# Two requests moved on SyncE's queue: the second batch's context and the expert weights of a gated cross-attention layer

## The chip, the cores and the metric

The kernel runs on one core of a Trainium2 chip. Its engines are TensorE (PE in the profile; its weight loads are PEld), VectorE (DVE), ScalarE (ACT), GpSimd (POOL) and SyncE (SP, which here only issues transfers). The metric is the device time of one launch in microseconds, lower is better. Several executions are timed, and one more is recorded by the profiler.

## The reference

The work is a gated cross-attention block followed by a gated mixture of experts, for 8 batches of 256 tokens with a context of 512 tokens, model width 128, 16 heads of width 8, and 8 experts of hidden width 256 of which each token takes 2. Cut to what matters:

```python
x = x + tanh(g_xattn[0]) * xattn(layernorm(x), ctx, ctx, mask, W_Q, W_K, W_V, W_O)
x = x + tanh(g_ffn[0])   * ffn(layernorm(x), Wg, W1, b1, W2, b2)

# xattn: Q, K, V = q @ W_Q.T, ctx @ W_K.T, ctx @ W_V.T, split into 16 heads of 8
#        softmax(Q @ K.T / sqrt(8), masked) @ V, then @ W_O.T
# ffn:   probs = softmax(x @ Wg); the two largest per token
#        out = sum over these two of p_e * (relu(x @ W1[e] + b1[e]) @ W2[e] + b2[e])
```

## The kernel before

**The pipeline.** Each batch passes through five stages, and one step of the program holds five batches in different stages: `p` (layer norm, q and k projections), `a` (row maxima of the scores, projection of v), `b` (scores, exponentials, values), `c` (output projection, routing, first experts) and `d` (remaining experts, store). The steps are: `first_step` with p = batch 0; then p = 1, a = 0; then p = 2, a = 1, b = 0; then p = 3, a = 2, b = 1, c = 0; and so on. Within a step each engine runs its work in 16 slots, in an order that the Python code writes out by hand. Every engine has its own such list, and they meet at semaphores.

**The row maxima.** Scores are computed twice: once in `max_scores` (L605) so that VectorE can reduce them to row maxima (L1017), and once in `scores` (L652), where the negated maxima are already part of the operands, so that ScalarE can take exponentials straight away (L890). The maxima are made in two halves. For each half VectorE negates them (L1022 to L1030), TensorE transposes them (L631), and SyncE writes them to a scratch array in DRAM (L406), waits for that, and reads them back as two extra rows of `q_stack` (L411). `scores` of unit 0 waits for the first half, `scores` of unit 8 for the second.

**The stacks.** q and k are split into three bf16 terms each. For batch 0 ScalarE and GpSimd share this; from batch 1 on GpSimd does all of it (`split_full`, L488 to L494), first q, then k. SyncE writes the parts to DRAM (`write_scratch`, L373, which waits for the split) and reads them back in the stacked layout (`read_stacks`, L384), in halves of eight requests each.

**SyncE's queue.** SyncE issues nearly all transfers, in program order, and each `hold` in its list stops everything behind it. In a step the order is: second half of the stacks of `a`; context and mask of `p`; `max_rows(b, 1)`; `write_scratch(p)`; `max_rows(a, 0)`; first half of the stacks of `p`; the six weight transfers, in the one step where b is batch 0; the store of `d`. The six are the output projection, the gate, and the weights and biases of the experts (two of them are 1 MB each). They share one semaphore, `ffn_in`, for which TensorE waits at the output projection of batch 0 and ScalarE at the first relu.

**Where the context is used.** `project_k(p)` (L571) stands in slot 6 of TensorE's list in every step but the first. It waits for `ctx_in`. All that follows in the list, maxima and scores alike, stands behind it. `keep_clock_up` (L615) issues products whose result is never read; five of them stand at the end of the step with a = batch 0.

**Masks.** GpSimd turns the mask of `a` into a bias (`mask_bias`, L505) at the start of its step, before it splits q and k of `p`.

Of the kernel before, what the change touches and what calls it, by code (L numbers as in the profile page):

```python
# [114 lines left out]
def count(batch, per, k):  # L115

    return per * batch.n + k


def hold(engine, semaphore, value):  # L120

    engine.wait_ge(semaphore, value)
    engine.nop(nofuse=True)


def first_step(step):

    step(Batch(0, 0), None, None, None, None)
# [17 lines left out]
def build(nc, x, ctxT, mask, gates, wqT, wkT, wvT, woT, wg, w1, b1, w2, b2, eye, out):  # L146
    with ExitStack() as stack:
        def sb(name, shape, dt):
            return stack.enter_context(nc.sbuf_tensor(name, shape, dt))

        def sem(name):
            return stack.enter_context(nc.semaphore(name))
# [23 lines left out]
        wo_sb = sb("wo_sb", [P, D], F32)  # L176
        wg_sb = sb("wg_sb", [P, E], F32)
        w1_sb = sb("w1_sb", [P, E, HC * P], F32)
        w2_sb = sb("w2_sb", [P, E, HC, D], F32)
        b1_sb = sb("b1_sb", [P, E, HC], F32)  # L180
        b2_sb = sb("b2_sb", [E, D], F32)
# [65 lines left out]
        ffn_in = sem("ffn_in")  # L247
# [90 lines left out]
        def _(sp):  # L338
# [4 lines left out]
            def load_ctx(n):  # L343
                if not n.early:
                    hold(sp, v_mm, count(n, 1, -1))
                sp.dma_start(ctx_sb[n.par][:, :], ctxT[bass.ds(n.n, 1)].rearrange("b d k -> d (b k)")
                             ).then_inc(ctx_in[n.par], 16)

            def load_mask(n):
                if not n.early:  # L350
                    hold(sp, maskb_ready, count(n, 1, -1))
                sp.dma_start(mask_sb[n.par][:, :, :], mask_tiles[:, n.tiles(), :]).then_inc(batch_mask_in[n.par], 16)
# [4 lines left out]
            for h in range(2):  # L357
                tiles = slice(h * half_tiles, (h + 1) * half_tiles)
                sp.dma_start(mask_all[:, tiles, :], mask_tiles[:, tiles, :]).then_inc(mask_in[h], 16)
            sp.dma_start(x_all[:, QT:2 * QT, :], x_tiles[:, QT:2 * QT, :]).then_inc(x_second_in, 16)  # L360
            sp.dma_start(gates_sb[:, :], gates).then_inc(gates_in, 16)

            def write_parts(p, parts, pair, scratch, _, high, split, written):
# [24 lines left out]
            def write_scratch(p):  # L388
                for job in ((k_job, q_job) if p.first else (q_job, k_job)):
                    write_parts(p, *job)  # L390

            def read_stacks(p, half):

                if p.early:
                    sp.wait_ge(stack_ones, p.par + 1)
                else:
                    hold(sp, st_mm, count(p, 2 * UNITS, -4 * UNITS + UNITS * (half + 1)))
                for job in ((k_job, q_job) if p.first else (q_job, k_job)):
                    read_stack(p, half, *job)

            def max_rows(a, half):

                hold(sp, neg_maxT_ready, count(a, 2, half + 1))
                if not a.early:
                    hold(sp, neg_max_in[a.par][half], 16 * MAX_DMAS * a.turn)
                sp.dma_start(max_scratch[a.par, half], neg_maxT[:, :]).then_inc(max_scratch_out, 16)  # L406
                hold(sp, max_scratch_out, count(a, 32, 16 * (half + 1)))
                rows = max_scratch[a.par, half].rearrange("(m j i) n -> j m i n", j=2, i=HALF)
                for j in range(2):
                    r0 = 64 * j + QK_ROWS  # L410
                    sp.dma_start(q_stack[a.par][r0:r0 + M_ROWS, half * HALF:(half + 1) * HALF, :], rows[j]  # L411
                                 ).then_inc(neg_max_in[a.par][half], 16)

            def store(d):
                hold(sp, out_ready, count(d, 1, 1))
                sp.dma_start(out[bass.ds(d.n, 1)].rearrange("b (t p) d -> p (b t) d", p=P), x_all[:, d.tiles(), :]
                             ).then_inc(out_done, 16)

            def step(p, a, b, c, d):
                if a and not a.first:  # L420
                    read_stacks(a, 1)
                if p and not p.early:
                    load_ctx(p)
                    load_mask(p)
                if b:
                    max_rows(b, 1)
                if p:
                    write_scratch(p)
                if a:
                    max_rows(a, 0)  # L430
                if p:
                    read_stacks(p, 0)
                if p and p.first:
                    read_stacks(p, 1)
                if b and b.first:
                    for dst, src in ((wo_sb[:, :], woT), (wg_sb[:, :], wg), (w1_sb[:, :, :], w1),
                                     (b1_sb[:, :, :], b1), (w2_sb[:, :, :, :], w2), (b2_sb[:, :], b2)):
                        sp.dma_start(dst, src).then_inc(ffn_in, 16)
                if d:
                    store(d)  # L440

            first_step(step)
            load_ctx(Batch(0, 1))
            sp.dma_start(wv_sb[:, :], wvT).then_inc(wv_in, 16)
            load_mask(Batch(0, 0))
            for half in range(2):
# [1 line left out]
            load_mask(Batch(0, 1))  # L448
            sp.dma_start(x_all[:, 2 * QT:, :], x_tiles[:, 2 * QT:, :]).then_inc(x_rest_in, 16)
            later_steps(sp, step)  # L450
            sp.wait_ge(out_done, 16 * B)

# [783 lines left out]
```

## Time and profile before

| | us |
|---|---|
| three timed executions | 394.94, 397.1, 399.16 (median 397.1) |
| profiled execution, its own time | 395.67 |
| its span in the trace | 393.5 |
| TensorE busy | 352.4 (90% of the span) |
| VectorE busy | 269.9 (69%) |
| ScalarE busy | 222.6 (57%) |
| GpSimd busy | 77.6 (20%) |

The span is what the trace covers; the execution's own time is 2.2 us longer. Times in the rows further on count from the span's start. In the 40 slices of the page (9.8 us each) TensorE is busy for 8, 2, 4, 5, 8, 9 and 9 tenths of the first seven, 7 tenths of the ninth (78.7 to 88.5 us), and 9 tenths or close to it from there to the last steps. The granted clock is below full in the second to fifth slice and in the ninth.

### The profile page before, as it was taken

To read this page: it belongs to the slowest core of one execution; us is meant where nothing else is said; L and a number is where in the kernel's file an instruction comes from. 1 tells how busy PE (TensorE), PEld (TensorE's weight loads), DVE (VectorE), ACT (ScalarE), POOL (GpSimd) and SP (SyncE) were. 2 spreads that over 40 slices of the span, in tenths; PEclk is the share of its full clock that TensorE was granted. 3 is DMA by queue.
4 is the path that set the end of the run, shared out by engine and by line. 5 is a ranking of instruction groups with operands and counts; after the bars stand their busy time and mean duration, and the time that the engine had idled before them with its cause. 6 is when DMAs were issued, how large, how long until landed. Compare 5 with 4: busy or idle time off the path is not lost.

```text
span 393.5 us, 8754 instructions
## 1 busy us (share of the span) xinstructions
PE 352.4 (90%) x2949; PEld 200.2 (51%) x2949; DVE 269.9 (69%) x638; ACT 222.6 (57%) x477; POOL 77.6 (20%) x112
## 2 busy tenths in 40 slices
PE   8245899878999899999999899989999999999785
PEld 3012334323655565555555555546555655657675
DVE  4449878948776887678776887688687964333443
ACT  3000667646666566656566666556665667773342
POOL 4725250304111401231120400240000000000000
PEclk9755899989999999999999999999999999999999
DMA  6563323831321034102511223102300000000000
GB/s 180 140 198 84 123 73 96 287 87 29 104 86 30 9 100 126 30 0 57 141 36 27 53 84 92 28 0 76 115 3 0 3 13 4 2 15 0 2 13 13
DMA packets 25636, 25.19 MB, mean 64 GB/s; under 512 B 3896, under 2 KB 21184, under 8 KB 25344
## 3 DMA queue, kind: packets, MB, share of 16 engines
q1 hardware_dynamic: 25168, 24.54, 22.1%
q8 instruction: 19, 0.31, 0.3%
q10 hardware_dynamic: 432, 0.20, 0.2%
q14 instruction: 17, 0.14, 0.1%
HBM read 17.25 MB, written 7.47 MB: 63 GB/s over the span
## 4 chain that ended last, share of the span: by engine, by line
PE 68%; DVE 11%; SPq 5%; issue 5%; DMA 5%; POOL 2%; ACT 2%; DVEq 0%; ACTq 0%; POOLq 0%
PE bank L674 14%; PE ffn_bank L774 12%; PE ffn_bank L756 10%; PE st_bank L652 8%; PE mx_bank L605 5%; PE mx_bank L756 4%; SPq L384 4%; DVE row_max L1017 3%; DVE acc L1126 2%; PE st_bank L774 2%; DVE xn L1005 2%; PE bank L571 2%; PE bank L695 2%; DMA ctx_sb<-in_ctxT 2%; PE bank L578 1%
## 5 line engine op out<-in xcount | busy, mean ns | idle before, releaser
L890 ACT ACTIVATE probs<-st_bank 128x512 f32<-128x512 f32 x256 | 139.4, 600 | 43.1 <-PE st_bank L652 43.1
L1017 DVE TENSOR_REDUCE row_max<-mx_bank 128x2 f32<-128x1024 f32 x107 | 130.8, 1222 | 43.9 <-PE mx_bank L605 43.4
L674 PE MATMUL bank<-probs,v_sb 128*32 128x256 f32 x1024 | 82.0, 392 | 0.0
L774 PEld LDWEIGHTS ffn_bank<-w_sb,h_sb 128*128 128x128 f32 x400 | 48.4, 191 | 22.6 <-issue 14.0
L774 PE MATMUL ffn_bank<-w_sb,h_sb 128*128 128x128 f32 x400 | 57.7, 287 | 1.7 <-DVE acc L1126 1.6
L932 ACT ACTIVATE h_sb<-ffn_bank,b_sb 128x256 f32<-128x256 f32 x90 | 37.8, 471 | 30.3 <-PE ffn_bank L756 30.3
L499 POOL TENSOR_TENSOR rstd<-var_eps,minus_half 128x2 f32<-128x2 f32 x16 | 11.2, 701 | 215.4 <-DVE var_eps L998 215.4
L652 PE MATMUL st_bank<-q_stack,k_stack 50*128 50x256 bf16 x512 | 52.4, 275 | 1.3 <-ACT probs L890 0.7
L756 PE MATMUL ffn_bank<-xn2T,w_sb 128*128 128x256 f32 x180 | 50.9, 405 | 0.0
L605 PE MATMUL mx_bank<-k_stack,q_stack 48*128 48x512 bf16 x214 | 42.4, 387 | 8.0 <-DVE row_max L1017 6.5
L756 PEld LDWEIGHTS ffn_bank<-xn2T,w_sb 128*128 128x128 f32 x180 | 30.5, 189 | 20.9 <-issue 18.5
L674 PEld LDWEIGHTS bank<-probs,v_sb 128*32 128x32 f32 x1024 | 20.2, 108 | 38.0 <-issue 37.8
L1126 DVE SCALAR_TENSOR_TENSOR acc<-ffn_bank,route_w,acc 128x128 f32<-128x128 f32 x100 | 30.2, 343 | 5.9 <-PE ffn_bank L774 5.0
L652 PEld LDWEIGHTS st_bank<-q_stack,k_stack 50*128 50x128 bf16 x512 | 15.5, 94 | 29.8 <-issue 18.6
L932 ACT ACTIVATE h_sb<-mx_bank,b_sb 128x256 f32<-128x256 f32 x38 | 16.0, 471 | 18.6 <-PE mx_bank L756 18.5
L1017 DVE TENSOR_REDUCE row_max<-ffn_bank 128x2 f32<-128x1024 f32 x17 | 20.7, 1220 | 6.6 <-PE ffn_bank L605 6.5
L756 PE MATMUL mx_bank<-xn2T,w_sb 128*128 128x256 f32 x76 | 20.5, 392 | 0.5 <-ACT xn2T L905 0.5
L605 PEld LDWEIGHTS mx_bank<-k_stack,q_stack 48*128 48x128 bf16 x214 | 10.8, 94 | 15.9 <-DVE row_max L1017 10.9
L1005 DVE TENSOR_SCALAR xn<-x_all,ln_mv,rstd 128x128 f32<-128x128 f32 (+1 forms) x32 | 15.9, 584 | 1.8 <-POOL rstd L499 1.8
L1126 DVE SCALAR_TENSOR_TENSOR acc<-st_bank,route_w,acc 128x128 f32<-128x128 f32 x28 | 8.5, 346 | 10.9 <-PE st_bank L774 10.7
L756 PEld LDWEIGHTS mx_bank<-xn2T,w_sb 128*128 128x128 f32 x76 | 12.9, 190 | 5.0 <-issue 2.9
L774 PE MATMUL st_bank<-w_sb,h_sb 128*128 128x128 f32 x112 | 15.2, 278 | 0.1
(111 smaller groups left out, 344.8 us busy)
## 6 DMA issues: line engine op xcount, KB each, us to landing
k_scratch<-k_parts SPq DMA_DIRECT2D x16, 256.0 KB, 3.2
k_stack<-k_scratch SPq DMA_DIRECT2D x32, 128.0 KB, 2.5
ctx_sb<-in_ctxT SPq DMA_DIRECT2D x8, 256.0 KB, 2.8
q_scratch<-q_parts SPq DMA_DIRECT2D x16, 128.0 KB, 2.4
k_stack<-k_scratch SPq DMA_DIRECT2D x32, 64.0 KB, 2.6
q_stack<-q_scratch SPq DMA_DIRECT2D x32, 64.0 KB, 1.9
w_sb<-in_w SPq DMA_DIRECT2D x2, 1024.0 KB
mask_all<-in_mask SPq DMA_DIRECT2D x2, 512.0 KB, 6.2
```

Source lines behind the costliest of these rows:

```text
L384: sp.dma_start(rows[p.par][r0:r1, pairs, :], scratch[p.par, j, slots, :, pairs, :].rearrange("t d i n -> (t d) i n")).then_inc(stack_in[p. ...
L499: gp.tensor_tensor(dst[:, :], var_eps[:, :], minus_half[:, :], ALU.pow).then_inc(ready, 1)
L605: mm = pe.matmul(target[:, j, :], q_stack[a.par][r0:r0 + QK_ROWS, i, qt * P:(qt + 1) * P], k_stack[a.par][r0:r0 + QK_ROWS, i, :], start=Tr ...
L652: mm = pe.matmul(st_bank[:, j, cc * S:(cc + 1) * S], k_stack[b.par][r0:r0 + rows, i, ch * P:(ch + 1) * P], q_stack[b.par][r0:r0 + rows, i, ...
L674: mm = pe.matmul(av_bank[VW * jj:VW * (jj + 1), (g % 2) * S:(g % 2 + 1) * S], v_sb[b.par][:, ch, 4 * g + jj, :], probs[:, g % 2, unit, jj ...
L756: mm = pe.matmul(bank_x[:, ch * S:(ch + 1) * S], w1_sb[:, x_, ch * P:(ch + 1) * P], xn2T[n.par][:, :], start=True, stop=True)
L774: mm = pe.matmul(target[:, k * P:(k + 1) * P], h_sb[:, x_ % 4, ch, t * P:(t + 1) * P], w2_sb[:, x_, ch, :], start=(ch == 0), stop=(ch == H ...
L890: act.activation(probs[:, g % 2, u % 4, j, :], st_bank[:, j, :], ACT.Exp, scale=SCALE).then_inc(probs_ready, 1)
L932: act.activation(h_sb[:, x_ % 4, ch, :], bank_x[:, ch * S:(ch + 1) * S], ACT.Relu, bias=b1_sb[:, x_, ch:ch + 1]).then_inc(h_ready, 1)
L1005: ln = dve.tensor_scalar(dst[:, t, :], x_all[:, bass.ds(2 * n.n + t, 1), :].rearrange("p t d -> p (t d)"), ln_mv[:, t, 0:1], rstd[:, t:t + ...
L1017: dve.tensor_reduce(row_max[:, qt, :, i], source[:, :, :], AX_X, ALU.max).then_inc(mx_read, 1)
L1126: dve.scalar_tensor_tensor(out=acc[c.par][:, t, :], in0=source[:, k * P:(k + 1) * P], scalar=route_w[c.par][:, t, x_:x_ + 1], in1=acc[c.pa ...
```

## The change

Two requests move on SyncE's queue. Nothing is added or taken away, and no other engine's list changes.

1. `load_ctx(Batch(0, 1))`, 256 KB, stood behind all of `first_step`, that is behind the sixteen reads of batch 0's stacks. Now it stands in the start sequence, behind the request for the second batch's x and ahead of the gates.
2. The six weight transfers stood at the end of the step with b = batch 0, behind the first half of the stacks of batch 2. Now they stand in the same step directly behind `max_rows(b, 1)` and ahead of `write_scratch(p)`.

```diff
@@ start of SyncE's program
             sp.dma_start(x_all[:, QT:2 * QT, :], x_tiles[:, QT:2 * QT, :]).then_inc(x_second_in, 16)
+            load_ctx(Batch(0, 1))
             sp.dma_start(gates_sb[:, :], gates).then_inc(gates_in, 16)
@@ step
                 if b:
                     max_rows(b, 1)
+                if b and b.first:
+                    for dst, src in ((wo_sb[:, :], woT), (wg_sb[:, :], wg), (w1_sb[:, :, :], w1),
+                                     (b1_sb[:, :, :], b1), (w2_sb[:, :, :, :], w2), (b2_sb[:, :], b2)):
+                        sp.dma_start(dst, src).then_inc(ffn_in, 16)
                 if p:
                     write_scratch(p)
@@ step, its end
                 if p and p.first:
                     read_stacks(p, 1)
-                if b and b.first:
-                    for dst, src in ((wo_sb[:, :], woT), (wg_sb[:, :], wg), (w1_sb[:, :, :], w1),
-                                     (b1_sb[:, :, :], b1), (w2_sb[:, :, :, :], w2), (b2_sb[:, :], b2)):
-                        sp.dma_start(dst, src).then_inc(ffn_in, 16)
                 if d:
                     store(d)
 
             first_step(step)
-            load_ctx(Batch(0, 1))
             sp.dma_start(wv_sb[:, :], wvT).then_inc(wv_in, 16)
```

SyncE's queue before, from the last reads of batch 0's stacks to the step behind it (the number behind a buffer's name is its parity; context 1 is the second batch's):

```order
L384 DMA q_stack0<-q_scratch 32x1024
L384 DMA q_stack0<-q_scratch 16x1024
L346 DMA ctx_sb1<-in_ctxT 128x512
L444 DMA wv_sb<-in_wvT 128x128
L352 DMA mask_sb0<-in_mask 128x2x512
L352 DMA mask_sb1<-in_mask 128x2x512
L449 DMA x_all<-in_x 128x12x128
```

SyncE's queue now, at its start:

```order
L354 DMA x_all<-in_x 128x2x128
L346 DMA ctx_sb0<-in_ctxT 128x512
L359 DMA mask_all<-in_mask 128x8x512 x2
L360 DMA x_all<-in_x 128x2x128
L346 DMA ctx_sb1<-in_ctxT 128x512
L362 DMA gates_sb<-in_gates 128x2
L374 DMA k_scratch<-k_parts 64x4x512 x2
```

Context 1 has gone from between the stack reads and the request for `wv_sb` to a place ahead of the first write of k parts.

SyncE's queue before, around the weights (b is batch 0; the reads of `stack0` are batch 2's, eight requests in each half):

```order
L411 DMA q_stack0<-max_scratch 2x1024 x2
L373 DMA q_scratch<-q_parts 64x4x256 x2
L373 DMA k_scratch<-k_parts 64x4x512 x2
...
L384 DMA k_stack0<-k_scratch 16x2048
L438 DMA wo_sb<-in_woT 128x128
L438 DMA wg_sb<-in_wg 128x8
L438 DMA w1_sb<-in_w1 128x2048
L438 DMA b1_sb<-in_b1 128x16
L438 DMA w2_sb<-in_w2 128x2048
L438 DMA b2_sb<-in_b2 8x128
L384 DMA q_stack0<-q_scratch 32x1024
```

The same stretch now:

```order
L412 DMA q_stack0<-max_scratch 2x1024 x2
L431 DMA wo_sb<-in_woT 128x128
L431 DMA wg_sb<-in_wg 128x8
L431 DMA w1_sb<-in_w1 128x2048
L431 DMA b1_sb<-in_b1 128x16
L431 DMA w2_sb<-in_w2 128x2048
L431 DMA b2_sb<-in_b2 8x128
L374 DMA q_scratch<-q_parts 64x4x256 x2
L374 DMA k_scratch<-k_parts 64x4x512 x2
```

The weights now stand between the maxima rows of batch 0 and the writes of batch 2's parts, and the two halves of batch 2's stack reads stand directly behind each other, with context and mask of batch 3 behind them.

## Rows read from the trace of the kernel before

**Rows 1.** The page: the chain that ended last, shares of the span by engine.

```profile
PE 68%; DVE 11%; SPq 5%; issue 5%; DMA 5%; POOL 2%; ACT 2%; DVEq 0%; ACTq 0%; POOLq 0%
```

**Rows 2.** Timeline of SyncE's queue: start us, us, queue, line, transfer, count.

```profile
10.12 1.33 SPq L373 DMA_DIRECT2D k_scratch<-k_parts  x2
...
23.34 0.42 SPq L346 DMA_DIRECT2D ctx_sb<-in_ctxT  x1
...
35.99 1.23 SPq L373 DMA_DIRECT2D k_scratch<-k_parts  x2
```

**Rows 3.** Timeline of the engines, 26 to 42 us; in brackets idle before, and releaser.

```profile
26.13 2.07 PE L571 MATMUL bank<-ctx_sb,wk_sb 128*128 128x512 f32 x2 [3.62 <-DMA ctx_sb<-in_ctxT]
27.26 1.05 POOL L505 TENSOR_SCALAR maskb<-mask_sb 128x1024 bf16<-128x1024 uint8 x1 [7.26 <-DMA mask_sb<-in_mask]
...
36.21 0.38 PE L631 MATMUL bank<-eye_b,neg_max_parts 128*16 128x128 bf16 x2 [3.17 <-DVE neg_max_parts L1030]
...
39.78 2.04 PE L615 MATMUL bank<-warm 128*128 128x512 bf16 x5
...
41.99 0.40 PE L652 MATMUL st_bank<-q_stack,k_stack 50*128 50x256 bf16 x4 [0.18 <-DMA q_stack<-max_scratch]
```

**Rows 4.** The chain in order of time, four of its transfers: start us, us, what.

```profile
24.28 2.83 DMA mask_sb<-in_mask
...
37.32 2.73 DMA max_scratch<-neg_maxT
...
40.48 1.38 DMA q_stack<-max_scratch
...
76.31 5.92 DMA ctx_sb<-in_ctxT
```

**Rows 5.** Transfers into `mask_sb`, first 100 us.

```profile
DMA to landing us min/median/max: 2.5/3.0/5.8
```

**Rows 6.** Stretches: length, busy time of each engine, granted clock, DMA share, GB/s.

```profile
8.00:10.00 2.00, 1.19 (x6) 0.34 (x4) 2.00 (x4) 1.08 (x4) 1.73 (x2) 1.00 0.05 11
...
42.00:44.00 2.00, 1.77 (x13) 0.63 (x13) 1.35 (x2) 1.59 (x4) 1.53 (x2) 1.00 0.39 114
```

**Rows 7.** The same view in quarters of a microsecond, where the clock changes.

```profile
41.25:41.50 0.25, 0.25 (x3) 0.00 (x0) 0.21 (x3) 0.00 (x0) 0.00 (x0) 0.75 0.05 16
...
82.25:82.50 0.25, 0.22 (x1) 0.23 (x2) 0.00 (x0) 0.00 (x0) 0.00 (x0) 0.67 0.00 0
...
85.75:86.00 0.25, 0.25 (x8) 0.00 (x0) 0.25 (x1) 0.24 (x1) 0.00 (x0) 1.00 0.92 205
```

**Rows 8.** Timeline of SyncE's queue, 52 to 73 us.

```profile
52.36 0.54 SPq L411 DMA_DIRECT2D q_stack<-max_scratch  x2
53.05 1.25 SPq L373 DMA_DIRECT2D q_scratch<-q_parts  x2
59.21 1.23 SPq L373 DMA_DIRECT2D k_scratch<-k_parts  x2
...
69.38 0.42 SPq L438 DMA_DIRECT2D wo_sb<-in_woT  x1
...
72.23 1.72 SPq L384 DMA_DIRECT2D q_stack<-q_scratch  x4
```

**Rows 9.** Timeline of TensorE, the same work in two steps.

```profile
52.19 1.13 PE L571 MATMUL bank<-ctx_sb,wk_sb 128*128 128x512 f32 x2
...
54.36 0.39 PE L615 MATMUL mx_bank<-warm 128*128 128x512 bf16 x1
54.68 0.58 PE L652 MATMUL st_bank<-q_stack,k_stack 50*128 50x256 bf16 x3
...
82.28 2.05 PE L571 MATMUL bank<-ctx_sb,wk_sb 128*128 128x512 f32 x2 [2.08 <-DMA ctx_sb<-in_ctxT]
...
86.02 0.39 PE L615 MATMUL mx_bank<-warm 128*128 128x512 bf16 x1
```

**Rows 10.** The page: what the DMA engines moved in each of 40 slices of 9.8 us.

```profile
GB/s 180 140 198 84 123 73 96 287 87 29 104 86 30 9 100 126 30 0 57 141 36 27 53 84 92 28 0 76 115 3 0 3 13 4 2 15 0 2 13 13
```

## The prediction

> **What bounds the kernel now.** I read the chain that ended last first. TensorE carries 68% of it [rows 1], and DMA, SyncE's queue and "issue" 5% each. Over the whole run the kernel is bound by TensorE, so an edit of SyncE's list can only gain where TensorE stands idle or runs slowly because a transfer is late. TensorE's timeline has two such places that belong to a context transfer: 3.62 us idle until 26.13 for the second batch's context [rows 3], and 2.08 us idle until 82.28 for the fourth batch's [rows 9]. The change aims at one with each half. A wait of TensorE is worth its length only if what follows it was waiting for TensorE, so the next view is the chain in order of time around each place.
>
> At 76 us the chain does run through the context: 5.92 us from its request to its landing [rows 4], then TensorE. At 24 us it does not. There it runs through the mask's transfer, asked for at 24.28 and landed 2.83 us later [rows 4], GpSimd's bias at 27.26 [rows 3], GpSimd's splits of q and k, SyncE's write of the k parts at 35.99 [rows 2], the maxima's write, 2.73 us, and their read back, 1.38 us [rows 4], to the first scores at 41.99 [rows 3]. The stall of 3.62 us lies beside this chain, not on it.
>
> **First edit, the second batch's context.** Three terms.
>
> What it frees on the chain: SyncE no longer spends the slot from 23.34 to the next request on this context. That slot is the 0.42 us of the row [rows 2] and 0.05 behind it, so the mask is asked for 0.47 us sooner. A mask transfer that nothing large stands ahead of landed in 2.5 us, this one in 2.83 [rows 4, 5]; that is between 0 and 0.33 us more. From the mask to the k parts GpSimd works nearly without a gap, 8.7 us from 27.26 to 35.99 [rows 2, 3], and none of that depends on the context, since the k projection is long done when GpSimd gets to it. I take 0.6 us saved (0.47 to 0.8).
>
> What becomes early and gains nothing: the k projection starts at about 26.13 - 3.62 = 22.5 instead of 26.13, and so the maxima of batch 0 and their transpose, at 36.21 [rows 3], come up to 3.6 us sooner. But their write to scratch stands on SyncE's queue behind the hold for the k parts, and goes out at 37.32 [rows 4] because the k write was only issued at 35.99. With the term above it goes out at 36.7. So 3.6 us of earliness become 0.6.
>
> What the earliness costs: the work at the end of that step (transpose, last maxima, v projection, the five unread products) now ends near 38.2 instead of 39.78 + 2.04 = 41.82 [rows 3], while the first scores come at 41.99 - 0.6 = 41.4. Before, TensorE was busy right up to the scores, and the granted clock rose to full in the quarter from 41.25 [rows 7], just in time. After, it stands idle for about 3.2 us ahead of them. An idle of 2.08 us was enough at 80 us for the clock to fall to half, in the quarter from 82.25, and it came back 3.42 us later, in the quarter from 85.75 [rows 7]. What half clock costs is read from the same work in two steps: from the start of the k projection to the next unread product it was 54.36 - 52.19 = 2.17 us at full clock and 86.02 - 82.28 = 3.74 us at half, a loss of 1.57 us [rows 9]. At the start of the step at 42 us TensorE is busy for only 1.77 of 2.00 us [rows 6], and its units wait for exponentials, so some of that is absorbed: 0.23 in 2.00 is 0.4 in 3.42 us, and as much again where a unit waits for VectorE's x, an estimate. I take 1.0 us. The bounds are 0, if the clock is held or the stretch falls into the idle, and 2.4 us, if it needs as long to rise as it did from the transpose at 36.21 to 41.36, 5.15 us [rows 3, 7], since 1.57 x 5.15 / 3.42 = 2.4.
>
> The transfer itself now runs at the start. The DMA engines are at 0.05 of their time and 11 GB/s between 8 and 10 us [rows 6], and the first write of k parts is issued only at 10.12 [rows 2]. 256 KB at 287 GB/s, the mean of the busiest slice of the page [rows 10], are 0.9 us, so with the engines free from about 8 it ends near 9. I cost it at nothing; without that cover it would delay the write by up to 0.9 us. The gates come 0.9 us or so later, and behind their tanh ScalarE only waits for TensorE's first product of the next step.
>
> Sum of the first edit: -0.6 + 1.0 = +0.4 us (from -0.8 to -0.5 + 2.4 + 0.9 = +2.8).
>
> **Second edit, the weights.** In the kernel before, six requests from 69.38 to 72.23 [rows 8], 2.2 MB with two of 1 MB, stand ahead of the second half of batch 2's stacks and of batch 3's context. They cost twice: SyncE issues for 2.85 us, and the context asked for at 76.31 lands behind them in 5.92 us [rows 4]. Without them the context is asked for at 76.31 - 2.85 = 73.5 and, at the 3 us of an unhindered transfer, lands near 76.5 (mask transfers have a median of 3.0 [rows 5]), 3.7 us before TensorE wants it at 82.28 - 2.08 = 80.2. Even at the old 5.92 us it would be there at 79.4. So the 2.08 us of idle [rows 9] go, and with them the half clock that follows, 1.57 us: 3.65 us. Next late behind it would be the second half of batch 1's maxima rows; their write and read back took 2.73 + 1.38 = 4.1 us behind a k write [rows 4] and will take less with nothing ahead, and they are due in unit 8, more than one unit behind the k projection. VectorE and ScalarE sat idle in that stall too, and take no part of the gain back. The lower end is 2.08 us, if the half-clock tail belongs to this execution and not to most.
>
> Where the weights stand now: behind the rows asked for at 52.36 to 52.90 and ahead of the q write, which was at 53.05 [rows 8]. 2.85 us of issuing push that write to 55.9, done at 57.15. The next thing on the queue is held for the k parts until 59.21 [rows 8], so 2.06 us are left; even a queue that fills up and stops SyncE for that long does no harm. Of the transfers, 2.2 MB at 287 GB/s, the mean of the slice in which they moved before [rows 10], are 7.7 us, from about 54 to 61.7. The k write of 59.21 may then land up to 2 us later; its readers are the last of the eight requests that ended at 69.38 [rows 8], and the maxima write ahead of those is asked for after the weights are through. I cost all this at 0 (0 to 0.5).
>
> A page of the Trainium skill speaks to this move. By "DMA: Bandwidth & Descriptors", section "Queues, rings and completion order", requests of one issuing engine are taken up in the order of its rings on each DMA engine, so what was asked for before the weights is not held up by them, and what comes after is. By that rule the sum stays at 393.1, and the slower rival below, 397.6, which needs the opposite of its first half, could not arise. The trace agrees with its second half (5.92 us for the context behind the weights [rows 4]) and has no row for the first.
>
> **The sum.** +0.4 - 3.65 = -3.25 us on the profiled execution: 395.67 - 3.25 = 392.4. That execution lies inside the spread of the timed ones (394.94, 397.1, 399.16); the middle of the four is 396.4, and from there the forecast is 393.1, or 0.8% less. About 1% is what a measurement of this kernel can tell from no change, so I expect a gain just under that.
>
> **The rivals.**
> - *The clock holds.* The idle ahead of the first scores is shorter than 3.2 us, or the clock does not fall in it. For it: at the start TensorE was busy for only 1.19 of the 2.00 us from 8 to 10 with the clock still full [rows 6]. In that case the first edit gives -0.6 and the total is -4.25: 392.1. Chance 0.22.
> - *The tail is not there in most executions.* The second edit gives only its idle, 2.08 us, and the first its +0.4: -1.7, or 394.7. For it: the timed executions differ by 4.2 us, so stalls and clock differ between them. Chance 0.20.
> - *The start goes badly.* Half clock for the longer stretch (+2.4) and the early context in the way of the first k write (+0.9) against -0.6 and -3.65: -0.95, or 395.4. Against it: the empty DMA stretch from 8 to 10 us [rows 6]. Chance 0.12.
> - *The weights hold up the maxima rows they stand behind, and it ends slower.* The two reads asked for at 52.36 land about 1.4 us later, at 54.3 at the latest, and unit 8 of the scores starts at 54.68 [rows 8, 9], 0.4 us of margin. If the first 1 MB transfer takes the DMA engines from them, they land as late as the context did behind the weights before, 5.92 us against some 2.7 [rows 4, 5], 3.2 us later. TensorE then waits 2.8 us and loses the clock for 1.57 more: +4.4, and the total is +1.15, or 397.6. It decides against the change from a delay of 0.4 + 3.25 - 1.57 = 2.1 us. Against it: the 1 MB request is issued 1 us after the second read. Chance 0.08.
> - *The change does not do what it says.* The context of batch 3 is still late, because SyncE is held ahead of it for something else (batch 0's last scores), and only +0.4 remains: 396.8. Against it: the reads at 72.23 went out as soon as the weights were issued [rows 8]. Chance 0.03.
>
> **How the numbers follow.** The forecast, 393.1, has 0.35, and its own range is 391.9 to 394.3 (clock term 0 to 2.2, mask 0.2 either way). The range for 8 in 10 goes from the lowest rival, 392.1, to the start's 395.4, widened on both sides by the 2.1 us by which timed executions lie off their median: 390.0 to 397.5. Faster by over 1% means under 392.4: most of the first rival and a quarter of the forecast, 0.26. Slower by over 1% means over 400.4, which no case reaches by itself: 0.06 for the slower rival with an unlucky measurement and for what I have not seen. The rest is 0.68.
>
> **What would show it.** In the changed kernel's timeline the k projection (L571) starts near 22.5, the first scores of batch 0 near 41.4 with an idle of about 3 us ahead of them, and the granted clock is at half for some 3 us around 41 to 45. The k write of batch 1 is near 35.4 and the maxima write near 36.7. The weights are issued from about 52.5, the q write near 55.5, and the k projection at about 80 us has no idle before it and takes 1.1 us. If the maxima write goes out near 33 instead, my reading of SyncE's hold is wrong and the first edit is worth up to 3 us more. If unit 8 of batch 0's scores waits for its rows, the slower rival is at work.

## The result, and the profile after

| | kernel before | changed kernel |
|---|---|---|
| timed executions, median | 397.66 us (18) | 394.75 us (18) |
| lowest, highest | 394.94, 402.07 | 394.0, 397.61 |
| profiled execution: span | 393.5 us | 392.5 us |
| its granted clock over the span | 0.96 | 0.947 |

The ratio is 0.9951, with a 95% interval of 0.993 to 0.9971: about 1.95 us (1.2 to 2.8) of 397.66. The medians of the table lie 2.9 us apart, which is more than the ratio says; why they differ stays open, and the experiments below go by the ratio too. An execution more than 1.5% above the fastest of its kernel is left out of the ratios, here the one of 402.07. The forecast was 3.25 us less, 0.8%. The sign is right and the time lies in the range, but the size does not hold: the change brought 0.6 of what was forecast.

The chain that ended last, from the page of the changed kernel, shares of the span by engine (before: [rows 1]):

```profile
PE 74%; DVE 10%; issue 5%; SPq 3%; DMA 3%; POOL 2%; ACT 2%; DVEq 0%; ACTq 0%; POOLq 0%
```

SyncE and DMA lose 2 points each and TensorE gains 6: two waits left the chain, and the span is only 1.0 us shorter. Some of TensorE's own work must have become longer.

TensorE and GpSimd in the changed kernel, 22 to 55 us (before: [rows 3, 9]):

```profile
22.55 2.07 PE L571 MATMUL bank<-ctx_sb,wk_sb 128*128 128x512 f32 x2
...
26.64 1.05 POOL L505 TENSOR_SCALAR maskb<-mask_sb 128x1024 bf16<-128x1024 uint8 x1 [6.73 <-DMA mask_sb<-in_mask]
...
32.20 0.38 PE L631 MATMUL bank<-eye_b,neg_max_parts 128*16 128x128 bf16 x2 [2.74 <-DVE neg_max_parts L1030]
...
35.77 1.65 PE L615 MATMUL bank<-warm 128*128 128x512 bf16 x5
...
41.32 0.61 PE L652 MATMUL st_bank<-q_stack,k_stack 50*128 50x256 bf16 x4 [3.90 <-DMA q_stack<-max_scratch]
...
54.61 1.12 PE L571 MATMUL bank<-ctx_sb,wk_sb 128*128 128x512 f32 x2
```

SyncE's queue over the same stretch and on to 76 us (before: [rows 2, 8]):

```profile
35.36 1.24 SPq L374 DMA_DIRECT2D k_scratch<-k_parts  x2
36.69 0.68 SPq L407 DMA_DIRECT2D max_scratch<-neg_maxT  x1
...
52.73 0.55 SPq L412 DMA_DIRECT2D q_stack<-max_scratch  x2
53.33 0.36 SPq L431 DMA_DIRECT2D wo_sb<-in_woT  x1
...
57.09 1.28 SPq L374 DMA_DIRECT2D q_scratch<-q_parts  x2
61.63 1.23 SPq L374 DMA_DIRECT2D k_scratch<-k_parts  x2
...
75.55 0.37 SPq L346 DMA_DIRECT2D ctx_sb<-in_ctxT  x1
```

Up to 41.3 us everything is where the forecast put it: the k projection at 22.55, the transpose of the maxima 4.0 us sooner (forecast: up to 3.6), the k write at 35.36, the maxima write right behind it at 36.69, the first scores at 41.32 behind 3.90 us of idle (forecast: about 3.2). Then comes the surprise. The next k projection is at 54.61 where it was at 52.19 [rows 9], although the step began 0.67 us sooner. The same view in quarters of a microsecond, and in twos (the column ahead of the last two is the granted clock; before: [rows 7]):

```profile
36.50:36.75 0.25, 0.25 (x2) 0.10 (x1) 0.25 (x2) 0.10 (x1) 0.00 (x0) 0.83 0.43 111
...
39.75:40.00 0.25, 0.00 (x0) 0.00 (x0) 0.00 (x0) 0.00 (x0) 0.00 (x0) 0.99 0.00 0
40.00:40.25 0.25, 0.00 (x0) 0.00 (x0) 0.00 (x0) 0.00 (x0) 0.00 (x0) 0.50 0.00 0
...
53.50:53.75 0.25, 0.25 (x6) 0.16 (x4) 0.00 (x0) 0.00 (x0) 0.00 (x0) 0.70 0.04 16
```

```profile
46.00:48.00 2.00, 2.00 (x8) 0.86 (x8) 1.45 (x2) 1.57 (x4) 0.00 (x0) 0.50 0.53 159
48.00:50.00 2.00, 2.00 (x12) 0.53 (x15) 1.63 (x5) 1.08 (x4) 0.61 (x2) 0.50 0.61 192
```

The clock had risen at 36.6, fell at 40.0, 2.6 us after the last unread product, and came back only at 53.6, 13.6 us later; in the two stretches shown TensorE is busy for 2.00 of 2.00 us at half clock. The first scores to the k projection took 13.29 us against 10.20 before (52.19 - 41.99 [rows 3, 9]): the half clock cost 3.1 us, not 1.0.

TensorE at the second place, 82 to 87 us (before: [rows 9]):

```profile
82.55 1.13 PE L571 MATMUL bank<-ctx_sb,wk_sb 128*128 128x512 f32 x2
...
84.72 0.39 PE L615 MATMUL mx_bank<-warm 128*128 128x512 bf16 x1
...
86.77 0.61 PE L711 MATMUL bank<-wo_sb,att_nT 128*128 128x128 f32 x4
```

No idle, full clock: from k projection to unread product 2.17 us against 3.74. TensorE was 2.35 us behind the kernel before when it came here (82.55 against 80.20) and is 1.30 us ahead at the unread product (84.72 against 86.02): 3.65 us, the forecast to the digit, in these two profiled executions. So the two profiles say -0.67 + 3.1 - 3.65 = -1.2 us, near the 1.0 by which the spans differ.

### The profile page after: what moved, and what is told of

Same layout as the page of the kernel before. It is cut to its first block, busy times and chain, and to the rows that moved or that the text cites. A ratio compares the mean times of both kernels' runs of the same rounds, so it can differ in the third digit from the quotient of the medians.

```text
span 392.5 us, 8754 instructions
## 1 busy us (share of the span) xinstructions
PE 355.9 (91%) x2949; PEld 201.9 (51%) x2949; DVE 269.1 (69%) x638; ACT 222.7 (57%) x477; POOL 77.6 (20%) x112
## 4 chain that ended last, share of the span: by engine, by line
PE 74%; DVE 10%; issue 5%; SPq 3%; DMA 3%; POOL 2%; ACT 2%; DVEq 0%; ACTq 0%; POOLq 0%
PE bank L674 15%; PE ffn_bank L774 13%; PE ffn_bank L756 10%; PE st_bank L652 9%; PE mx_bank L605 5%; PE mx_bank L756 5%; DVE row_max L1017 3%; PE st_bank L774 3%; DVE xn L1005 2%; SPq L385 2%; DVE acc L1126 2%; PE bank L695 2%; PE bank L578 2%; PE bank L571 1%; PE bank L739 1%
## 5 line engine op out<-in xcount | busy, mean ns | idle before, releaser
L652 PE MATMUL st_bank<-q_stack,k_stack 50*128 50x256 bf16 x512 | 53.2, 281 | 4.9 <-DMA q_stack<-max_scratch 3.9
L756 PE MATMUL mx_bank<-xn2T,w_sb 128*128 128x256 f32 x76 | 21.3, 405 | 0.5 <-ACT xn2T L905 0.5
L774 PE MATMUL st_bank<-w_sb,h_sb 128*128 128x128 f32 x112 | 16.0, 289 | 0.1
```

Of the source, the lines that this page charges most:

```text
L652: mm = pe.matmul(st_bank[:, j, cc * S:(cc + 1) * S], k_stack[b.par][r0:r0 + rows, i, ch * P:(ch + 1) * P], q_stack[b.par][r0:r0 + rows, i, ...
L756: mm = pe.matmul(bank_x[:, ch * S:(ch + 1) * S], w1_sb[:, x_, ch * P:(ch + 1) * P], xn2T[n.par][:, :], start=True, stop=True)
L774: mm = pe.matmul(target[:, k * P:(k + 1) * P], h_sb[:, x_ % 4, ch, t * P:(t + 1) * P], w2_sb[:, x_, ch, :], start=(ch == 0), stop=(ch == H ...
```

## The experiments

Two things had to be told apart: is the missing gain the clock in the step from 41 us (theory 1), or is the second edit worth less in most executions than in the profiled one (theory 2)? The first two kernels each hold one edit, the next two change what TensorE does ahead of the first scores. The stretch from the first scores of batch 0 to the next k projection is used as the measure of that step, 10.20 us in the first profile of before. A number such as 0.9976 (0.9944 to 1.0009) is a ratio with its 95% interval. Ratios are to the kernel before, run in the same session.

**The first edit alone.** Diff to the changed kernel:

```diff
-                if b and b.first:
-                    for dst, src in ((wo_sb[:, :], woT), (wg_sb[:, :], wg), (w1_sb[:, :, :], w1),
-                                     (b1_sb[:, :, :], b1), (w2_sb[:, :, :, :], w2), (b2_sb[:, :], b2)):
-                        sp.dma_start(dst, src).then_inc(ffn_in, 16)
                 if p:
                     write_scratch(p)
...
+                if b and b.first:
+                    for dst, src in ((wo_sb[:, :], woT), (wg_sb[:, :], wg), (w1_sb[:, :, :], w1),
+                                     (b1_sb[:, :, :], b1), (w2_sb[:, :, :, :], w2), (b2_sb[:, :], b2)):
+                        sp.dma_start(dst, src).then_inc(ffn_in, 16)
                 if d:
                     store(d)
```

> Only the first edit: the second batch's context is asked for in the start sequence, the weights stay where they were. Theory 1 (the missing gain is TensorE's clock in the step at 41 us): the first scores of batch 0 come 0.67 us sooner, the clock is at half for some 13 us from 40, the k projection of that step starts 2.4 us later than the 52.19 of the kernel before, and the kernel is 2.4 us slower, a ratio of 1.006. Theory 2 (the first edit is neutral, and the weights' gain is smaller in most executions than in the profiled one): ratio 0.998 to 1.001.

Measured: 1.0049 (1.0013 to 1.0086).

```profile
41.08 0.40 PE L652 MATMUL st_bank<-q_stack,k_stack 50*128 50x256 bf16 x4 [3.19 <-DMA q_stack<-max_scratch]
...
53.54 1.12 PE L571 MATMUL bank<-ctx_sb,wk_sb 128*128 128x512 f32 x2
```

From scores to k projection it is 12.46 us, with 10.2 us of it at half clock. The edit by itself makes the kernel slower, near the 1.006 of theory 1 and outside the range of theory 2.

**The second edit alone.**

```diff
             sp.dma_start(x_all[:, QT:2 * QT, :], x_tiles[:, QT:2 * QT, :]).then_inc(x_second_in, 16)
-            load_ctx(Batch(0, 1))
...
             first_step(step)
+            load_ctx(Batch(0, 1))
```

> Only the second edit: the weights behind the maxima rows, the second batch's context where it was. Theory 1: the idle of 2.08 us ahead of the k projection at 80 us and the half clock behind it go, 3.65 us, a ratio of 0.991, and the clock is full from 41.4 on. Theory 2: most executions have only the idle to lose, 2.1 us or less, a ratio of 0.995, that of the whole change.

Measured: 0.9976 (0.9944 to 1.0009). Its k projection at the second place, without idle and at full clock:

```profile
81.48 1.12 PE L571 MATMUL bank<-ctx_sb,wk_sb 128*128 128x512 f32 x2
```

From the k projection of the step before to the output projection of batch 0 it is 32.17 us (53.53 to 85.70), where the kernel before took 35.71 (52.19 to 87.90). The profile gains 3.5 us there, yet the time is only 1 us less. Theory 1 fails here, and theory 2 expected more too.

**Both edits, 20 unread products.**

```diff
-                            keep_clock_up(5, av_bank)
+                            keep_clock_up(20, av_bank)
```

> Both edits, and 20 unread products in place of 5 at the end of the step with a = batch 0, so that TensorE is busy until about 40.5 us instead of 37.4. Theory 1: the clock does not fall at 40.0, the first scores stay at 41.3, the k projection of the next step starts near 51.5 instead of 54.6, and the sum of both edits is -0.67 - 3.65 = -4.3 us, a ratio of 0.989. Theory 2: the clock there is worth nothing in the end, ratio 0.995 as for the change.

Measured: 0.9875 (0.9832 to 0.9917). TensorE in this kernel, around the first scores and at the k projection:

```profile
35.43 4.72 PE L615 MATMUL bank<-warm 128*128 128x512 bf16 x20
40.95 0.40 PE L652 MATMUL st_bank<-q_stack,k_stack 50*128 50x256 bf16 x4 [0.80 <-DMA q_stack<-max_scratch]
...
51.15 1.12 PE L571 MATMUL bank<-ctx_sb,wk_sb 128*128 128x512 f32 x2
```

Fifteen products more, whose results nobody reads, shorten the run by some 3 us against the changed kernel. From scores to k projection it is 10.20 us, to the digit that of the kernel before. What was lost in the step at 41 us was the clock.

**Both edits, maxima rows ahead of the k write.**

```diff
-                if p:
-                    write_scratch(p)
-                if a:
+                if a and a.first:
+                    write_parts(p, *q_job)
                     max_rows(a, 0)
+                    write_parts(p, *k_job)
+                else:
+                    if p:
+                        write_scratch(p)
+                    if a:
+                        max_rows(a, 0)
```

> Both edits, and in the step with a = batch 0 SyncE handles the maxima rows of batch 0 between the write of batch 1's q parts and that of its k parts, instead of behind both. Theory 1: the maxima are written at about 33.1 instead of 36.7, the first scores start at about 37.4 with TensorE busy up to them, so the clock stays full: 3.9 us of earliness and 3.1 us of clock, -7 us on the change, a ratio of 0.98 to the kernel before. Rival: batch 1's stacks, whose k parts are still only ready at 35.3 us and now wait for the rows' round trip, are late for its maxima in slot 4, and take back all but 1 or 2 us: ratio 0.990 to 0.993.

Measured: 0.9812 (0.977 to 0.9854), 391.32 us, the best of all kernels here. SyncE's queue and TensorE in it (the kernel is five lines longer, so `scores` is L657 here):

```profile
33.43 0.33 SPq L407 DMA_DIRECT2D max_scratch<-neg_maxT  x1
34.85 0.58 SPq L412 DMA_DIRECT2D q_stack<-max_scratch  x2
35.52 1.24 SPq L374 DMA_DIRECT2D k_scratch<-k_parts  x2
...
36.16 2.34 PE L620 MATMUL bank<-warm 128*128 128x512 bf16 x5
...
38.43 0.44 PE L657 MATMUL st_bank<-q_stack,k_stack 50*128 50x256 bf16 x4
```

The rows go out at 33.43 instead of 36.69, the k write is hardly later (35.52 against 35.36), and TensorE is busy until the scores. It is 10.36 us from them to the k projection at 48.79, so the stacks of batch 1 are in time and the rival falls.

**The kernel before, a second profile.** No edit.

> The kernel before, unchanged, a second profile. Asked: is the loss that the weights cause (idle ahead of the k projection at 80 us, and half clock behind it) the same 3.65 us in another execution? Theory 1 (the second edit is worth what was forecast): about 2 us of idle and a granted clock of a half behind it again. Theory 2 (the tail belongs to some executions only): the idle is there, the clock stays full, and the stretch from that k projection to the next output projection is 1.5 us shorter.

Measured: one execution, of 401.27 us, and no ratio. TensorE at the second place:

```profile
85.17 2.08 PE L571 MATMUL bank<-ctx_sb,wk_sb 128*128 128x512 f32 x2 [3.03 <-DMA ctx_sb<-in_ctxT]
```

The idle is 3.03 us, with half clock behind it. And its step at 41 us, in twos:

```profile
44.00:46.00 2.00, 1.58 (x11) 0.62 (x11) 2.00 (x3) 1.66 (x4) 0.00 (x0) 1.00 0.62 182
46.00:48.00 2.00, 1.91 (x8) 0.72 (x6) 1.35 (x2) 1.34 (x3) 0.00 (x0) 0.59 0.53 152
48.00:50.00 2.00, 2.00 (x15) 0.62 (x15) 1.63 (x5) 1.46 (x3) 0.94 (x3) 0.50 0.66 142
```

The kernel before loses its clock in this step as well, in this execution and not in the first one: 12.30 us from scores to k projection (41.83 to 54.13) in place of 10.20. The execution is a long one, but the same stretch of 12.30 us stands in two of the second edit alone that took 395.29 and 394.3 us. The profile on which the forecast rests shows one of two courses.

**The second edit alone, a second profile.** No edit to the kernel above.

> The kernel with the second edit alone, unchanged, a second profile. Its first profile gained 3.5 us in the stretch around 80 us and gave 2.1 back at the end, where the clock fell once more, and its start was 1.3 us longer. Theory 1: the 3.5 us are there again, start and end differ from profile to profile. Theory 2: the late start and the dip at the end are there again, so they belong to the edit.

Measured: the gain around 80 us is there again (no idle at 83.33), the dip at the end is not, first scores again late at 43.09, and 12.30 us to the k projection. So start and end vary from execution to execution; the later start was refuted as a property of the edit by its third and fourth profile, 41.56 and 42.05.

**Both edits, more products inside the step.**

```diff
+                        if b and b.first and slot < 4:
+                            keep_clock_up(2, av_bank)
```

> Both edits, and in the first four slots of the step with b = batch 0 two more unread products of 128 rows each, into a bank that is free there, 0.43 us apiece at half clock. Asked: why the clock stayed at half for 13.6 us. Theory 1 (the scores and maxima of 48 or 50 rows alone do not bring it back, full products do): it is back by 46 to 48 us instead of 53.6, the k projection comes at 53 to 54 instead of 54.6, ratio 0.990 to 0.995. Theory 2 (what TensorE does there makes no difference): back near 53 as before, and the products cost 1 to 3 us, ratio 1.000.

Measured: 0.9894 (0.9821 to 0.9967). The clock:

```profile
44.00:46.00 2.00, 2.00 (x10) 0.75 (x6) 1.37 (x2) 1.09 (x2) 0.00 (x0) 0.50 0.55 156
46.00:48.00 2.00, 2.00 (x11) 0.57 (x9) 0.86 (x2) 1.46 (x3) 0.00 (x0) 0.58 0.62 174
48.00:50.00 2.00, 2.00 (x17) 0.98 (x16) 1.69 (x2) 1.33 (x3) 0.00 (x0) 1.00 0.58 153
```

It is back near 47.7 instead of 53.6, and the k projection comes at 53.76 instead of 54.61, both as theory 1 has it. But one profile is all there is of it, and its 6.8 us at half clock are also what the second profile of before shows in this step, from 46.35 to 53.2, without products added. So theory 1 is not shown. The interval touches that of the changed kernel, so that this also saves time is likely, not shown either.

**The first edit alone, 20 unread products.** The diff is that of the 20 products, on the first kernel of this section.

> The first edit alone with 20 unread products in place of 5. Theory 1: its loss was the clock alone, so it turns from a ratio of 1.005 to about 0.998, the 0.67 us by which the rows come sooner. Theory 2 (something else of the first edit costs, such as its transfer in the start sequence): still slower than before, 1.002 or more.

Measured: 0.9995 (0.9948 to 1.0042), from 1.0049, with intervals that overlap, and between what the two theories give. From scores to k projection 10.20 us again. The products ran until 42.3 here and held up the scores by about a microsecond, so the early context was not paid out.

**The kernel before against itself, with a third profile.**

> The kernel before against itself: what a comparison of this kernel tells from no change. Ratio 1.000, with an interval of about 0.4% either way. Its profile is the third; if the loss around 80 us comes from the weights, it shows idle ahead of that k projection again, and the stretch from the k projection of the step before to the output projection of batch 0 is over 35 us, against 32.2 in every kernel with the second edit so far.

Measured: 1.0000 (0.9963 to 1.0036). The idle ahead of the k projection at 82.28 is 1.45 us, and the clock stays full behind it; from k projection to output projection it is 34.26 us, not over 35 as expected.

**The second edit alone, timed twice more.**

> The second edit alone, timed again: its first ratio, 0.9976, fits neither the 3.5 us of its profile nor the gap of 0.97% between the change and the first edit alone. Theory 1 (the second edit is worth 2.4 to 4 us, and the first measurement was low by chance): 0.990 to 0.994. Rival (without the first edit the start is later, 43.3 and 43.1 us for the first scores against 42.0 and 41.8, and takes a third of the gain back): 0.996 to 0.998, and first scores beyond 43 again.

> The second edit alone, in the same session as the first edit alone. Theory 1: 0.992. Theory 2: 0.9966, the mean of its two measurements so far.

Measured: 0.9956 (0.9921 to 0.9992) and 0.9973 (0.9937 to 1.001). With 0.9976 the mean is 0.9968: 1.3 us, where 3.65 were forecast.

**The first edit alone, timed again.**

> The first edit alone, in the same session. Theory 1 (rows 1.2 us sooner, half clock costs 1.6 us more than in the kernel before on average): 1.001. Rival (the half clock costs the 3.1 us of the changed kernel's profile in most executions): 1.005, as in its first measurement.

Measured: 1.0024 (0.9986 to 1.0061). Mean of the two 1.0037, 1.5 us slower. Its profiled execution took 402.47 us, and no number here is from its trace.

**Rows ahead of the k write, one product in place of five.**

```diff
-                            keep_clock_up(5, av_bank)
+                            keep_clock_up(1, av_bank)
```

> As the kernel with the maxima rows ahead of the k write, and one unread product in place of five at the end of the step with a = batch 0. There TensorE was busy with these products until 38.5 us, the rows having landed at about 36.8. Theory: the first scores start near 37, 1.4 us sooner, the clock still rises, as TensorE stays busy; ratio 0.978. Rival: TensorE is idle for half a microsecond, the clock rises a window later, and it is no better than 0.981.

Measured: 0.990 (0.9865 to 0.9936), against 0.9812 with five.

```profile
37.74 0.61 PE L657 MATMUL st_bank<-q_stack,k_stack 50*128 50x256 bf16 x4 [0.33 <-DVE row_max L1022]
...
51.21 1.12 PE L576 MATMUL bank<-ctx_sb,wk_sb 128*128 128x512 f32 x2
```

```profile
38.00:42.00 4.00, 3.56 (x19) 1.16 (x17) 3.68 (x8) 2.45 (x5) 1.75 (x2) 0.50 0.79 202
42.00:46.00 4.00, 4.00 (x21) 1.29 (x15) 2.77 (x5) 2.63 (x6) 0.00 (x0) 0.50 0.50 155
46.00:50.00 4.00, 4.00 (x29) 1.06 (x25) 2.99 (x5) 2.17 (x4) 2.52 (x5) 0.51 0.54 154
```

The scores come 0.7 us sooner (37.74 against 38.43), the clock stays at half until 50, and from scores to k projection it is 13.47 us instead of 10.36. Four unread products, 1.7 us of TensorE's time at half clock, were worth 3.5 us. With five the clock was back at full at 38.6.

**Rows ahead of the k write, nothing else.** The diff is that of the rows, on the kernel before.

> The kernel before with nothing but the maxima rows of batch 0 moved ahead of the write of batch 1's k parts. Theory (the hold for the k parts only bites when the maxima are early, which the first edit makes them): the maxima were only ready at 37.0 anyway and went out at 37.32, so all that is gained is a round trip without 256 KB ahead of it, 1.3 us: ratio 0.997. Rival (the order on SyncE's queue is the whole gain of that kernel): 0.985 to 0.990.

Measured: 1.0013 (0.9975 to 1.0051). The rival falls. The order on SyncE's queue is worth nothing that shows as long as the maxima are not early.

**Rows ahead of the k write, first edit, no second edit.** The diff is that of the rows, on the first edit alone.

> The kernel with the maxima rows ahead of the k write (0.9812) without the second edit: context early, rows early, the weights at their old place. Its distance from 0.9812 is the worth of the second edit in a third setting. Theory 1 (the weights cost what the profiles of before show around 80 us, 1.7 to 5.4 us, 3.2 on average): 0.989, and its k projection at 77 us waits for its context. Theory 2 (they cost what the timed runs of the second edit alone gave, 1.4 us): 0.985.

Measured: 0.9876 (0.982 to 0.9932), to 0.9812 with the second edit: 2.5 us between them, with intervals that overlap. Its k projection waited 1.66 us for its context. It does not decide between 3.2 and 1.4.

**What the granted clock of every execution shows.** Each execution lists its span and its mean granted clock. Of those that the ratios use, twice the missing share of the clock, times the span, is the time at half clock, since the clock has two levels in these rows, 1.2 and 2.4 GHz. Means:

| kernel | executions | time, us | time at half clock, us |
|---|---|---|---|
| before | 92 | 397.2 | 36.5 |
| first edit | 22 | 399.1 | 42.7 |
| second edit | 36 | 396.1 | 38.7 |
| both | 18 | 395.0 | 39.5 |
| both, 20 products | 6 | 393.5 | 30.8 |
| both, rows ahead | 6 | 391.2 | 28.8 |
| both, rows ahead, one product | 7 | 393.1 | 39.4 |

The second edit removes an idle and does not shorten the time at half clock. The tail behind the stall is gone from its place, but the clock dips elsewhere, for instance for 6.8 us from 369 in the first profile of the second edit alone, where the first profile of before has full clock. Two terms then give the times of the three kernels. One is what TensorE no longer waits: 1.2 us for the first edit (first scores at 41.2 in the mean of four profiles with it and 42.4 of seven without), 2.0 us for the second (idle of 2.08, 3.03, 1.45, 1.18, 1.65, 2.82 and 1.66 us in the seven profiles without it). The other is the difference in time at half clock, at the 1.57 / 3.42 = 0.46 us each of [rows 7, 9]. First edit: -1.2 + 0.46 x 6.2 = +1.7, measured +1.5. Second: -2.0 + 0.46 x 2.2 = -1.0, measured -1.3. Both: -3.2 + 0.46 x 3.0 = -1.8, measured -1.95. This is an account after the fact, from means of different executions, and it hangs on the price of half clock. The step at 41 us itself lost 3.1 us in its 13.6 at half clock in the profile of the changed kernel, 0.23 us each; at that price the same sums come to +0.2, -1.5 and -2.5. So the account is argued, not shown, and the loss of the first edit is the part that it explains least surely.

## Why the prediction was wrong, point by point

- *What bounds the kernel, the stall of 3.62 us beside the chain.* Right in the first profiles. The k projection moved by 3.6 us, and the first scores by 0.67, held by the k write as told. In one of seven profiles without the first edit, the fourth of the second edit alone, the chain did run through the context (asked for at 23.14, landed 2.79 us later).
- *First edit, 0.6 us saved on the chain.* Right in the two first profiles (0.67), too small over more of them (1.2): with no context ahead of it the mask lands in 2.37 to 2.50 us (four profiles), with it in 2.83 to 3.54 (six).
- *First edit, idle of 3.2 us ahead of the scores, and the clock falls in it.* Right: 3.90 us, and the clock fell at 40.0. In the first edit alone it was 3.19 us, and the clock fell at 41.6, just behind the first scores.
- *First edit, the transfer at the start costs nothing.* Right. The first write of k parts goes out at 9.92, where it did at 10.12 [rows 2].
- *First edit, the half clock costs 1.0 us, 2.4 at most.* Mis-sized, and outside its bound: 3.1 us in the profile. I read the recovery time off the stretch behind the other stall, 3.42 us, and off the one ahead of the first scores, 5.15 us [rows 3, 7]. Both are stretches of other work. In this step it took 13.6 us in the changed kernel and 10.2 in the first edit alone. Against the kernel before in other executions the term is smaller. In the seven profiles without the first edit (three of the kernel before, four of the second edit alone), first scores to k projection took 10.20, 12.30, 10.19, 10.19, 12.30, 12.31 and 10.19 us, 11.1 on average, against 13.29 and 12.46 with it: some 1.8 us. With the 1.2 us saved the first edit comes to +0.6 by these profiles, and it measured +1.5; the rest is open.
- *Second edit, 3.65 us.* This is the step that fails: that what TensorE gets back around 80 us comes out in the time. At the place itself the mechanism and the size are right: no idle, no half clock, and the weights hid where they were put. From the k projection of the step before to the output projection the seven profiles without the second edit took 33.88 to 37.60 us, 35.3 on average (35.9 in the three of the kernel before), and the four of the edit alone 32.15 to 32.17. That is 3.1 us gained at the place on average, 2.7 without the profile of 401.27 us. Yet alone the edit measured 1.3 us, so well over 1 us is lost elsewhere. The idle is 2.0 us on average and goes; the 1.57 us of half clock behind it was taken as gained for the whole run, and the time at half clock over the run does not fall (38.7 against 36.5 us). Where it comes back differs from profile to profile, and why it does is open. The forecast of 3.25 us thus had two terms off, this one by 2.3 us too much gain and the first edit by 1.1 us too little loss.
- *The rival "the tail is not there in most executions".* Its total, 394.7, is the measured 394.75, by luck: its terms were +0.4 and -2.08, and alone the edits measured +1.5 and -1.3. Of its condition the profiles show that much: the tail was there in three of the seven without the edit (the k projection at the second place took 2.05, 2.08 and 1.62 us, in the others 1.12 or 1.13).
- *Weights ahead of the q write cost 0.* Right. The issuing of the weights took 3.6 us and not 2.85, and the q write went out 4.0 us later (57.09); the k write was held by the k parts until 61.63 all the same, and unit 8, at 57.10, had its rows without a wait. What the Trainium skill says in "DMA: Bandwidth & Descriptors", section "Queues, rings and completion order", that requests of one engine are taken up in order on each DMA engine, agrees with that: the rows asked for at 52.73, ahead of the weights, were not late, and the slower rival did not arise.
- *Both terms together.* +0.4 and -3.65 were forecast. Alone they measured +1.5 and -1.3, which add up to +0.2, and together -1.95. That they give more together than apart is seen in the time at half clock (42.7 and 38.7 alone, 39.5 together, 36.5 before). Why the two edits share it so is not settled.

An idle of 3.90 us that ended with the read of the maxima rows was followed by half clock, and 15 products put into it took the loss away. The Trainium skill describes the same course in "TensorE: Matmul & The Clock Gate", section "HAM oscillation — how this bites in real kernels": a kernel that falls back to half clock at every wait for a transfer. The trace agrees for this wait; the shorter ones of 0.80 us in the kernel with 20 products and of 0.90 and 0.93 in others left the clock at full.

## What to carry to other kernels

Work that comes early only helps if what follows it comes early too; otherwise it opens an idle ahead of the next work, and the clock of TensorE can fall in it. Here the same early context was a loss of 1.5 us alone, and with the rows moved ahead of the k write, so that the earliness is paid out, it is part of a gain of 7.5 us (0.9812). Before pricing a half-clock stretch from one profile, look at several, as its length and place differed from execution to execution here. A gain at its place need not arrive in the time (for the weights about 3 us at the place against 1.3 in the time), and the mean granted clock that each timed execution lists tells whether an edit removes such time or only moves it.

## What the runs showed of the hardware

- Between 40.0 and 53.6 us the granted clock of the changed kernel stayed at half, while TensorE's records fill 1.92 to 2.00 us of each stretch of 2.00 from 42 on. With two more products in four slots it was back at 47.7, in one profile.
- In the seven profiles without the first edit the clock fell in this step three times, 4.5 to 4.7 us behind the first scores and with TensorE at work. In those three the idle ahead of the first scores was 1.07, 1.00 and 1.07 us, in the four others 0.18, 0.90 and 0.93 us and none. This is a pattern in seven profiles and was not tested.
- The changed kernel's times spread less (394.0 to 397.61) than those of before (394.94 to 399.43, without 402.07). Its granted clock over the span is 0.944 to 0.952 in all 18, that of the kernel before 0.943 to 0.969. This fits a kernel that loses the clock in the step at 41 us nearly every time, where the kernel before does in some; only one trace of it is there to show the place.
- The kernel before against itself gave 1.0000 with an interval of 0.37% either way. Single intervals for the second edit, 0.9976, 0.9956 and 0.9973, needed all three to tell 1.3 us from nothing.
